# Two-layer graph kernel: three copies instead of four empty each q/k bank, and the last batch's tiles run in another order

**Profile.** The page is one execution under the profiler, slowest core; times in us unless marked ns, Lnnn a source line. Parts: engine busy times, 40 slices in busy tenths (PEclk is TensorE's granted clock), DMA queues, the critical chain, the costliest instruction groups (busy, mean ns, idle before and its releaser), DMA issues.

```text
span 686.3 us, 14843 instructions
## 1 busy us (share of the span) xinstructions
PE 667.6 (97%) x4846; PEld 631.3 (92%) x4846; DVE 440.4 (64%) x1346; ACT 350.8 (51%) x832; POOL 390.1 (57%) x443
## 2 busy tenths in 40 slices
PE   9999999999999999999999999999999999999991
PEld 9899988999899998999889998999989999899970
DVE  2835756767557686477675676666756767646476
ACT  3943384355833377352852638525583346714253
POOL 3797676526784178633875257742678317834303
PEclk9999999999999999999999999999999999999996
DMA  9428215355182533626245271625607253233232
GB/s 315 160 63 287 65 48 166 124 165 194 37 259 88 181 109 99 206 76 229 61 126 180 86 249 47 188 103 153 214 31 258 92 163 129 84 101 94 91 110 75
DMA packets 59435, 94.48 MB, mean 138 GB/s; under 512 B 5392, under 2 KB 21904, under 8 KB 59408
## 3 DMA queue, kind: packets, MB, share of 16 engines
q1 hardware_dynamic: 58992, 93.87, 41.9%
q10 hardware_dynamic: 416, 0.27, 0.1%
HBM read 85.72 MB, written 8.39 MB: 137 GB/s over the span
## 4 chain that ended last, share of the span: by engine, by line
PE 93%; ACT 2%; DVE 2%; issue 1%; DMA 1%; POOL 0%; DVEq 0%; POOLq 0%
PE hop L982 9%; PE hop L983 9%; PE hop L984 9%; PE hop L1063 8%; PE hop L1062 8%; PE hop L1064 8%; PE gen L982 7%; PE gen L984 7%; PE gen L983 7%; PE misc L982 2%; PE misc L984 2%; PE misc L983 2%; PE hop L1174 2%; PE si_b L1174 2%; PE si_b L1175 2%; PE hop L1111 2%
## 5 line engine op out<-in xcount | busy, mean ns | idle before, releaser
L390 POOL TENSOR_TENSOR a_lo<-m_unit,a_hi 128x512 fp32r<-128x512 f32 x128 | 163.8, 1297 | 34.9 <-ACT a_hi L538 23.9
L982 PE MATMUL hop<-z_cat,a_hi 128*128 128x256 f32 x512 | 144.8, 283 | 0.0
L984 PE MATMUL hop<-z_cat,a_lo 128*128 128x256 f32 x512 | 144.1, 281 | 0.0
L983 PE MATMUL hop<-z_cat,a_hi 128*128 128x256 f32 x512 | 144.0, 281 | 0.0
L1062 PE MATMUL hop<-y_cat,a_hi 128*128 128x258 f32 x480 | 135.9, 283 | 0.2 <-DVE stage L774 0.2
L1063 PE MATMUL hop<-y_cat,a_hi 128*128 128x258 f32 x480 | 136.0, 283 | 0.0
L1064 PE MATMUL hop<-y_cat,a_lo 128*128 128x258 f32 x480 | 134.3, 280 | 0.0
L478 POOL TENSOR_TENSOR xn<-xw,xn 128x256 f32<-128x256 f32 x64 | 47.1, 736 | 95.1 <-ACT xw L642 95.1
L982 PEld LDWEIGHTS hop<-z_cat,a_hi 128*128 128x128 f32 x512 | 96.4, 188 | 0.0
L983 PEld LDWEIGHTS hop<-z_cat,a_hi 128*128 128x128 f32 x512 | 96.4, 188 | 0.0
L984 PEld LDWEIGHTS hop<-z_cat,a_lo 128*128 128x128 f32 x512 | 96.4, 188 | 0.0
(11 more groups left out here) (193 smaller groups left out, 1502.9 us busy)
## 6 DMA issues: line engine op xcount, KB each, us to landing
m_unit<-adjT_dram SPq DMA_DIRECT2D x128, 256.0 KB, 5.1
stage<-adj_dram SPq DMA_DIRECT2D x128, 256.0 KB, 4.4
stage<-xT_dram SPq DMA_DIRECT2D x32, 256.0 KB, 3.6
xn<-x_dram SPq DMA_DIRECT2D x16, 512.0 KB, 4.8
out_dram<-v_sb SPq DMA_DIRECT2D x14, 512.0 KB, 3.4
out_dram<-v_sb SPq DMA_DIRECT2D x3, 256.0 KB, 2.1
xw<-Wk_dram SPq DMA_DIRECT2D x1, 512.0 KB, 5.7
xn<-bk_dram SPq DMA_DIRECT2D x1, 384.0 KB, 8.1
```

Of the source, the lines that this page charges most:

```text
L390: TT(a_lo[:, jt, cols], m_unit[:, u % MR, :], a_hi[:, jt, cols].bitcast(F32), ALU.subtract)\
L982: mm(o, l_hi, r_hi, start=first, stop=False)
L983: mm(o, l_hi, r_lo, start=False, stop=False)
L984: return mm(o, l_lo, r_hi, start=False, stop=last)
```

**Timings so far.**

| | before |
|---|---|
| median of 3 runs | 686.0 us (685.79 to 686.35) |
| the profiled execution, its own time | 688.09 us |
| its span | 686.3 us |
| granted TensorE clock, mean | 0.99 of full speed |
| TensorE matmuls busy | 667.6 us (97%) |
| VectorE busy | 440.4 us (64%) |
| ScalarE busy | 350.8 us (51%) |
| GpSimd busy | 390.1 us (57%) |
| chain that ended last, TensorE's share | 93% |

**Reference program.**

```python
# layer 0
Xw = X @ Wv + bv
e = leaky_relu(sj[:, None, :] + si[:, :, None] + ab[0], negative_slope=0.2)
alpha_matrix = A * exp(e)
transition = alpha_matrix / (sum(alpha_matrix, axis=-1, keepdims=True) + 1e-12)
for k in range(3):
    H = H + Xk @ Wk[k] + bk[k]
    Xk = einsum('bij,bjd->bid', transition, Xk)
x = layernorm(x + relu(H))
# layer 1 (64 wide q and k)
q, k = split(einsum('bnd,ed->bne', x, W_qk), 2, axis=-1)
v = einsum('bnd,ed->bne', x, W_v)
scores = einsum('bnd,bmd->bnm', q, k) / 64 ** 0.5
w = softmax(sum(scores * adj_matrix, axis=-1, keepdims=True), axis=1)
x = layernorm(x + w * v)
```

**Change tried.** A q/k half's high parts are made by three ScalarE copies instead of four: q once, k once (to the lower half), and then q's second copy from `q_hi` in SBUF, under a semaphore of its own. VectorE's low part of q waits for the first copy, that of k for the second, and subtracts the lower half. In the last batch transpose 3 comes after score unit 0, and q/k half 1 before v tile 3; VectorE's and ScalarE's orders follow. The v tiles of the last batch take the three `gen` banks in turn.

```diff
         def v_bank(front, j):
-            return bank(U_V + j) if front else gen[(2, 0, 1, 2)[j % 4]]
+            return bank(U_V + j) if front else gen[(2, 0, 1)[j % 3]]
...
             # ScalarE, qk_hi_copy
-                nc.scalar.copy(q_hi[0:E, cols], b[0:E, :])
-                nc.scalar.copy(q_hi[E:2 * E, cols], b[0:E, :]).then_inc(qk_hi_done, 1)
-                nc.scalar.copy(k_cat[E:2 * E, cols], b[E:2 * E, :])
+                nc.scalar.copy(q_hi[0:E, cols], b[0:E, :]).then_inc(qk_hi_done, 1)
                 nc.scalar.copy(k_cat[0:E, cols], b[E:2 * E, :]).then_inc(qk_hi_done, 1)
+                act.wait_ge(qk_hi_done, nth(g, 2 * NH, 2 * h + 1))
+                nc.scalar.copy(q_hi[E:2 * E, cols], q_hi[0:E, cols].bitcast(F32)).then_inc(q_dup_done, 1)
...
             # ScalarE, last batch
                     x1t_hi_copy(g, front, 2)
                     x1t_hi_copy(g, front, 3)
+                    qk_hi_copy(g, front, 1)
                     v_copy(g, front, tail, 3)
-                    qk_hi_copy(g, front, 1)
...
             # VectorE, qk_lo_part
-                V.tensor_tensor(k_cat[E:2 * E, cols], b[E:2 * E, :], k_cat[E:2 * E, cols].bitcast(F32),
+                V.tensor_tensor(k_cat[E:2 * E, cols], b[E:2 * E, :], k_cat[0:E, cols].bitcast(F32),
                                 ALU.subtract).then_inc(qk_lo_done, 1)
...
             # VectorE, last batch
+                    x1t_lo_part(g, front, 2)
                     score_unit(g, 0)
-                    score_unit(g, 1)
-                    x1t_lo_part(g, front, 2)
                     x1t_lo_part(g, front, 3)
-                    score_unit(g, 2)
-                    score_unit(g, 3)
+                    for u in range(1, TPH):
+                        score_unit(g, u)
                     qk_lo_part(g, front, 1)
...
             # TensorE, v_tile, last batch
-                elif j in (3, 4):
-                    pe.wait_ge(v_copied, nth(g, NT, (1, 4)[j - 3]))
-                elif j == 7:
-                    pe.wait_ge(v_copied, nth(g, NT, 5))
+                elif j == 3:
+                    pe.wait_ge(v_copied, nth(g, NT, 1))
+                elif j in (6, 7):
+                    pe.wait_ge(v_copied, nth(g, NT, j - 2))
...
             # TensorE, score_unit
                 if u == 0:
                     pe.wait_ge(s_pad, 1)
                     pe.wait_ge(qk_lo_done, nth(g, 2 * NH, 2))
+                    pe.wait_ge(q_dup_done, nth(g, NH, 1))
...
                 if u == TPH:
                     pe.wait_ge(qk_lo_done, nth(g, 2 * NH, 3))
+                    pe.wait_ge(q_dup_done, nth(g, NH, 2))
...
             # TensorE, last batch
                     x1_transpose(g, front, 2)
                     score_unit(g, front, 0)
-                    score_unit(g, front, 1)
                     x1_transpose(g, front, 3)
-                    score_unit(g, front, 2)
-                    score_unit(g, front, 3)
+                    for u in range(1, TPH):
+                        score_unit(g, front, u)
+                    qk_half(g, front, 1)
                     v_tile(g, front, 3)
-                    qk_half(g, front, 1)
                     v_tile(g, front, 4)
                     v_tile(g, front, 5)
```

More of the change, by code:

```diff
@@ L196, in bass_gnn_pair @@
         qk_hi_done = sem("qk_hi_done")
+        q_dup_done = sem("q_dup_done")
         a_hi_act = sem("a_hi_act")
```

**After the run.** Run time went down by 0.68%.

| | before | after |
|---|---|---|
| median, 6 runs each | 686.17 us (685.73 to 688.01) | 681.58 us (681.18 to 683.9) |
| ratio | | 0.9932, 95% interval 0.9913 to 0.995 |
| the profiled execution, its own time | 688.09 us | 681.44 us |
| its span | 686.3 us | 679.6 us |
| TensorE matmuls busy | 667.6 us | 660.8 us |

The kernel is 4.6 us faster, where 1.2 us were forecast.

The account below looks back on a forecast made before the run. TensorE, busy 97% of the span, was taken to set the time. Overlapped batches counted zero; the last batch gave 1.13 us plus 0.08, so 1.2 us off 686.0: 684.8 us, range 684.2 to 685.9.

Parts of the forecast that it names:

- What bounds the kernel: Whole kernel: TensorE sets the time, busy for 97% of the span.
- The overlapped batches counted as zero: Seven batches that overlap another: TensorE waits for none of the changed work there, so earlier or shorter copies give zero.
- The last batch: Only batch expected to gain, having no other to fill its gaps: 1.13 us up to score unit 4, plus 0.08.
- The 0.08 us for a first matmul without a gap: Last batch, added to the 1.13 us at score unit 4: 0.08 us for a matmul that follows without a gap.
- The duplicate of q from SBUF: Second q copy, now reading SBUF: a twice as tall copy takes 635 ns, against 0.58 us for the one replaced.
- The way to slower: Overlapped batches: third copy, awaited by score units 0 and 4, holds TensorE 0.2 us in 14 halves, 687.6 us.
- The chances: Whole kernel: faster by over 0.2% (under 684.63 us) 0.38, within 0.2% 0.58, slower 0.04.
- Within 0.2%: Whole kernel: time changes by no more than 0.2%, chance 0.58.

**Why the prediction was wrong.**

**What bounds the kernel: right.** TensorE's share of the chain that ended last is 93% before and 95% after.

**The overlapped batches counted as zero: this is the step that failed.** The prediction said that the view of waits shows TensorE waiting for nothing of the changed work there, so the earlier copies would give nothing. They gave most of the gain: 0.36 us in each of seven batches, 2.5 us, and 0.45 us once more behind the first (that these 0.45 us have the same cause is inferred: they are absent with VectorE's order alone changed, and 0.2 of them came back with the low part of k held back). The cause is on VectorE. It took score units 2 and 3 behind the low part of k, that part waited for the fourth ScalarE copy, and TensorE needed the banks of units 2 and 3 for units 6 and 7. With three copies the low part of k starts 1.33 us after the first copy of the q/k half rather than 2.41 us, as it waits for the second copy instead of the fourth, and as the low part of q ahead of it waits for the first copy instead of the second. Units 6 and 7 then find their banks free 1.1 us ahead of time. Two runs show it. With four copies kept and VectorE taking unit 2 ahead of the low part of q and unit 3 ahead of that of k, the kernel took 682.99 us against 685.86. With three copies and the low part of k held back to 0.17 us behind where the fourth copy had put it, it took 686.55 us.

**Why the rows that were read did not show it.** A matmul of 512 columns is recorded as 0.39 us long, and the next one starts after 0.23 us. The view of waits of the matmuls counts only time outside such records, so the lateness of 0.10 us before unit 6 and 0.04 us before unit 7 is not in it. The two matmuls that begin units 6 and 7 were recorded 0.50 us long, and the next start came 0.34 us later instead of 0.23: that second half of the loss, 0.1 us each, looks like work. The distance from start to start showed all of it: 0.22, 0.34, 0.27 and 0.33 us where 0.12, 0.23, 0.24 and 0.23 are normal. The Trainium skill, "Perfetto Trace Analysis", under "Tensor Engine Instruction (MATMUL, LD_WEIGHTS)", says that the end of a TensorE record is an estimate and not observed; the overlapping records of this trace agree with that.

The trace of the kernel before did show the cause in another row. Asked of the weight loads, the same view puts their waits for VectorE's score units first, with 2.7 us in 9 waits: about 0.31 us before unit 7 in each of the seven overlapped batches, and two in the last batch. After the change only those two are left, 0.5 us. The 0.31 us are not the loss itself, as a weight load runs ahead of its matmul, but they name the place and the engine that it waited for. The prediction judged by the rows of the matmuls alone.

**The last batch: right in its path, 1.1 us for 1.2.** Counted from the entry into this part, the transposes of tile 2 were forecast 0.55 us earlier and came 0.53 us earlier. The start of q/k half 1 was forecast 1.06 us earlier and came 0.99, after a wait of 0.17 us on record where 0.4 were forecast (by the starts, 0.57 instead of 0.23 us behind the matmul before, it was 0.34 us late). Score unit 4 was forecast 1.13 us earlier and came 1.04. The 0.08 us for a first matmul without a gap did not come: its successor still started 0.31 us later. With the three copies and the old order of the last batch the kernel took 682.08 us; in its trace the copies alone bring 0.6 of the 1.1 us.

**The duplicate of q from SBUF: right.** It was estimated just above the 0.58 us of a copy from PSUM, from a taller copy of 635 ns; it took 0.62 us.

**The way to slower: did not happen, but is near.** It had TensorE held 0.2 us per half by the third copy, q's duplicate. In the changed kernel no overlapped batch waits for it. With that copy cut into four pieces, which made it end 0.3 us later, score unit 4 was held: 0.11 us in the first batch, and in the six others 0.02 us with the next matmul 0.10 us late on top.

**The chances.** "Within 0.2%" was held most likely on the strength of the view of waits. What would have pointed at the other 3.0 us is the list of waits of the weight loads, and then how closely score unit 6 follows VectorE's unit 2: it started within 0.1 us of its end.

Left open: what sets the 0.34 us after a matmul that had to wait for a semaphore was not tried. The timed gain (4.6 us; by the ratio's interval 3.4 to 6.0) is larger than the 4.0 us that the traces add up to (2.5 + 0.45 + 1.1). By their times, 2 of 6 executions before the change had the slow start and 1 of 6 after it. Without these three the medians are 685.90 and 681.44 us, 4.5 us apart; against the 17 executions with the quick start that the kernel before had beside the experiments (685.52 us) it is 4.1 us. The remaining 0.5 us lie between two sets of executions of the kernel before, and their cause is open.

**What to carry to other kernels.**

On an engine that is busy 97% of the span, an empty list of waits of its matmuls does not mean that nothing holds it: ask for the waits of its weight loads too (here 2.7 us in 9 waits, which named VectorE's score units). Then compare the distances from start to start of equal matmuls in a steady stage, and look at every place where one is longer than its neighbours. Waits of 0.1 us count when they sit in each of seven batches. When two engines share a bank in turn, an in-order engine's wait for something else (here for the copies that k's low part needs, where TensorE wants that low part only after score unit 7) delays everything queued behind it; either release that wait earlier or move it behind the work that frees the bank.

**What the runs showed of the hardware.**

A matmul of 512 columns that follows a wait is followed by its successor after 0.31 to 0.34 us instead of 0.23. So each such wait costs TensorE 0.1 us more than the time it lasts. This was seen in all seven overlapped batches before the change, and in the last batch both before and after it. The weight loads go with it. Without a wait (after the change), unit 6's first weights were loaded from 102.46, ahead of their matmul at 102.58, and the next ones from 102.58. With the wait (before it), the first load began at 105.08, just before its matmul at 105.09, and the next one at 105.19, 0.1 us behind it. A wait is not the only thing that brings this: before the change, the first matmul of 512 columns behind four transposes of 128 columns was followed after 0.31 us too (657.61 to 657.93), with no wait on record, and its weight load also began only 0.02 us ahead of it. That the late load is what costs the 0.1 us was not tried.

The same start of the kernel ran at two paces. The share of busy time from 5 to 8 us, before the change and then after it (columns: the stretch, its length, busy us and count of instructions of TensorE's matmuls, its weight loads, VectorE, ScalarE, GpSimd, then the granted clock, the DMA share, GB/s):

```profile
5.00:8.00 3.00, 3.00 (x17) 3.00 (x16) 0.00 (x0) 1.85 (x3) 0.00 (x0) 1.00 1.00 361
```

```profile
5.00:8.00 3.00, 3.00 (x25) 3.00 (x25) 0.00 (x0) 1.79 (x3) 0.00 (x0) 1.00 1.00 362
```

17 matmuls against 25 in the same 3 us of the same code: they started 0.213 us apart before the change up to about 13 us, and 0.112 us apart after it from about 6 us on. Before the change the slow pace lasted until 14.1 us: the first matmuls of 262 columns were 0.22 us apart, those behind them 0.12. The granted clock stands at 1.00 in both rows. Runs with three copies alone and with the VectorE order alone started at the quick pace (24 and 25 matmuls), the other two experiments at the slow one (17), so it does not go with the kernel; the times of the kernel before fall into both groups, 17 of 27 up to 686.5 us and 10 from 687.5 on. In all six traces the slow pace goes with a time of the later group of its kernel, the quick one with a time of the earlier. It is worth 2.4 us here. The Trainium skill, "TensorE: Matmul & The Clock Gate", under "What's actually happening", says that the number of slow matmuls at a kernel's start varies from run to run. The counts here agree with it; which engine state lies behind the two paces is not shown by the granted clock of these rows.
